# A twelve-stage decoder on one core: order of work in the odd slots of paired attention, key mask as a 32-row product, decay keys ahead of negations

## The edit

In the odd slots of paired attention (L0a, L0x, L2x) TensorE does the bank step, the values and the divisors first and the transposes last; VectorE empties the bank in slots 5 and 7 ahead of its copies of the transposes. ScalarE copies `xnT` between the two units of slot 4 and no longer behind them. The spread of the reciprocals over the 8 features of a head goes from VectorE to GpSimd. In L2x the key mask is added by products over 32 rows, with weights that have ones in the first row of each quarter and zeros elsewhere, in the same quarter of the array as the score product. In L3a GpSimd lays out the next keys ahead of the negations of a batch's first slot.

```diff
+            if key_mask:
+                then(nc.gpsimd.memset(first_rows[:], 1.0))
+                for j in range(QUADS):
+                    rows = first_rows[32 * j:32 * j + 32, :]
+                    then(nc.gpsimd.affine_select(out=rows, in_=rows, compare_op=ALU.is_ge, fill=0.0, base=0,
+                                                 pattern=[[0, S]], channel_multiplier=-1))
...
+                def repeated(g, a, b):
+                    pool.wait_ge(*r_steps.at(g, b + 1))
+                    nc.gpsimd.tensor_tensor(rrep[:, batch(b)].rearrange("p (h d) -> p h d", h=H),
+                                            rrec[:, b, :].unsqueeze(2).to_broadcast([128, H, HD]),
+                                            zero[:].unsqueeze(2).to_broadcast([128, H, HD]), ALU.add).then_inc(r_ready.sem, 1)
...
+                        if not (first and b < 2):
+                            repeated(*before(g, a, b, 2, G))
...
                         for j in quads:
-                            mm(S_BANK[j][:], lhsT=p.ident_bf[:], rhs=bias.unsqueeze(1).to_broadcast([128, PER, S]),
-                               start=True, stop=False)
+                            if key_mask:
+                                part = slice(32 * j, 32 * j + 32)
+                                mm(S_BANK[j][:], lhsT=first_rows[part, :], rhs=bias[part, :].unsqueeze(1).to_broadcast([32, PER, S]),
+                                   start=True, stop=False, tile_position=(32 * j, 0))
+                            else:
+                                mm(S_BANK[j][:], lhsT=p.ident_bf[:], rhs=bias.unsqueeze(1).to_broadcast([128, PER, S]),
+                                   start=True, stop=False)
...
# TensorE, slot k: turned(k) holds the transposes of slot k - 1
+                        if k % 2 == 0:
+                            turned(k)
                         if k == 3 and not first:
                             outputs(g - 1)
-                        if (steps or k < 1) and not (first and k < 1):
-                            h, ha, hk = before(g, a, k, 1, PAIRS)
-                            transposes(h, ha, 2 * hk, first)
-                            transposes(h, ha, 2 * hk + 1, first)
                         ... # bank step, values, divisors
+                        if k % 2 == 1:
+                            turned(k)
...
# ScalarE
+                            if u == 9 and not last:
+                                start(g + 1, 1 - a)
...
-                        if k == 4 and not last:
-                            start(g + 1, 1 - a)
...
# VectorE
-                    dve.wait_ge(*r_steps.at(g, b + 1))
-                    v.tensor_copy(rrep[:, batch(b)].rearrange("p (h d) -> p h d", h=H),
-                                  rrec[:, b, :].unsqueeze(2).to_broadcast([128, H, HD])).then_inc(r_ready.sem, 1)
...
+                        if not last and k in (5, 7):
+                            front(g + 1, 1 - a, RUNNING_STEPS[k - 4] + 1)
+                        copied(k)
...
-                            if k >= 5:
+                            if k == 6:
                                 front(g + 1, 1 - a, RUNNING_STEPS[k - 4] + 1)
...
# GpSimd, decay attention
                     for b in range(steps):
-                        negate(g, a, 2 * b)
                         ... # keys of batch b + 1
+                        negate(g, a, 2 * b)
                         negate(g, a, 2 * b + 1)
```

More of the change, by code:

```diff
@@ L469, in paired_attention16 @@
         scaled_mask = t("scaled_mask", [128, PER])
-        spare = t("spare", [128, 1])
+        spare, zero = t("spare", [128, 1]), t("zero", [128, 1])
         if masked:
             score_bias = t("score_bias", [128, 1 if causal else 2, 1 if causal else G, S], BF16)
+        if key_mask:
+            first_rows = t("first_rows", [128, S], BF16)
         if key_mask or where_mask:
@@ L490, in prepare @@
             then(nc.gpsimd.memset(spare[:], 0.0))
+            then(nc.gpsimd.memset(zero[:], 0.0))
             then(nc.gpsimd.memset(scaled_mask[:], scale))
@@ L505, in paired_attention16 @@
         norm = Norm(p, ctx, name)
-        prepared = 11 + 2 * causal
+        prepared = 12 + 2 * causal + 5 * key_mask
         FIRST_STEPS = (2, 3, 0, 1, 4) if cross else (0, 1, 2, 3, 4)
@@ L692, in pairs, with turned @@
                             front(g, a, step, True)
+                    def turned(k):
+                        if (steps or k < 1) and not (first and k < 1):
+                            h, ha, hk = before(g, a, k, 1, PAIRS)
+                            transposes(h, ha, 2 * hk, first)
+                            transposes(h, ha, 2 * hk + 1, first)
                     for k in range(steps or 4):
@@ L852, in pairs, with copied @@
                             front(g, a, step, True)
+                    def copied(k):
+                        if (steps or k < 1) and not (first and k < 1):
+                            h, ha, hk = before(g, a, k, 1, PAIRS)
+                            copy_out(h, ha, 2 * hk, first)
+                            copy_out(h, ha, 2 * hk + 1, first)
+                            if k % 2 == 0:
+                                reciprocals(h, hk // 2)
                     for k in range(steps or 5):
@@ L858, in pairs @@
                             divided(g - 1)
[L859 to L864, removed]
                         if k == 1 and not first and b_o:
```

## The computation

```python
x = x + attn_L0(norm(x), causal=True)                # L0a
x = x + xattn_L0(norm(x), ctx, where(mask, s, NEG))  # L0x: mask per query and key
...
x = x + xattn_L2(norm(x), ctx, key mask)             # L2x: one mask row of keys for each batch
...
x = x + attn_L3(norm(x))                             # L3a: scores times exp(-0.01 |i - j|)
# in each, per batch and head:
p = exp(s - max(s)); out = (p @ v) / sum(p)          # s is 128 x 128
```

## Baseline

| what | before |
|---|---|
| time, median of 3 | 2717.61 us |
| profiled execution: own time / span | 2717.35 / 2715.6 us |
| TensorE, VectorE, ScalarE, GpSimd busy | 80%, 76%, 57%, 27% |
| L0a, L0x, L2x, L3a: first to last | 40 to 284, 307 to 590, 1684 to 1931, 2063 to 2308 us |
| four exponentials and sums of a unit | about 1.4 us; 128 units a stage |
| spread of one batch's reciprocals on VectorE (`rrep`), L0a | 0.23 to 1.04 us, often 0.45 |
| ScalarE waiting for row maxima: L0a, L0x, L2x | 56.6, 85.7, 56.0 us |

### One profiled run, no edit

The page is one execution under the profiler, slowest core; times in us unless marked ns, Lnnn a source line. Parts: engine busy times, 40 slices in busy tenths (PEclk is TensorE's granted clock), DMA queues, the critical chain, the costliest instruction groups (busy, mean ns, idle before and its releaser), DMA issues. The chain is left out here.

```text
span 2715.6 us, 58012 instructions
## 1 busy us (share of the span) xinstructions
PE 2174.2 (80%) x16812; PEld 1390.2 (51%) x16812; DVE 2070.9 (76%) x6508; ACT 1549.9 (57%) x6701; POOL 723.4 (27%) x1042
## 2 busy tenths in 40 slices
PE   5999899989998976367804887999886988799935
PEld 2555455547775555257702443555443555466624
DVE  6888799988886768844735776888797999588777
ACT  4777566663333422033404997777546888466657
POOL 2111322310000000675766664111143222000022
PEclk9999899999998977578956998999987899899967
DMA  6400000000000004166711000000000000000000
GB/s 197 151 1 1 25 25 24 24 1 1 0 0 1 1 24 163 44 197 210 216 61 58 2 1 16 17 16 16 1 1 1 2 1 1 28 21 15 0 8 24
DMA packets 58490, 108.42 MB, mean 40 GB/s; under 512 B 11728, under 2 KB 15376, under 8 KB 58000
## 3 DMA queue, kind: packets, MB, share of 16 engines
q1 hardware_dynamic: 40848, 72.28, 8.0%
q0 software_dynamic: 8192, 16.79, 2.1%
q10 hardware_dynamic: 9216, 16.78, 1.6%
HBM read 61.77 MB, written 44.04 MB: 39 GB/s over the span
## 5 line engine op out<-in xcount | busy, mean ns | idle before, releaser
L741 ACT ACTIVATE L0x_probs<-bank,L0x_nmax 128x128 f32<-128x128 f32 x512 | 179.8, 377 | 86.5 <-DVE L0x_nmax L769 85.7
L741 ACT ACTIVATE L0a_probs<-bank,L0a_nmax 128x128 f32<-128x128 f32 x512 | 179.8, 378 | 61.0 <-DVE L0a_nmax L775 56.6
L741 ACT ACTIVATE L2x_probs<-bank,L2x_nmax 128x128 f32<-128x128 f32 x512 | 179.8, 378 | 58.4 <-DVE L2x_nmax L775 56.0
L1126 ACT ACTIVATE L3a_probs<-L3a_scored,L3a_nmax 128x128 f32<-128x128 f32 x512 | 197.5, 389 | 21.3 <-POOL L3a_nmax L963 13.5
L2473 ACT ACTIVATE L2a_probs<-bank,L2a_nmax 128x128 f32<-128x128 f32 x512 | 179.7, 424 | 24.1 <-DVE L2a_nmax L2516 18.7
L2390 POOL TENSOR_TENSOR L2a_vmask<-L2a_v,L2a_temperature 128x512 f32<-128x512 f32 x128 | 130.8, 1044 | 70.5 <-PE bank L2407 63.6
L1394 ACT ACTIVATE L0f_relu<-bank 128x512 f32<-128x512 f32 x128 | 75.7, 597 | 120.6 <-PE bank L1348 120.6
L1689 POOL DMA_INDIRECT slot_x<-L1f_xn_all,L1f_rows x128 | 123.6, 966 | 78.4 <-DVE L1f_rows L1905 39.7
L1699 POOL DMA_INDIRECT L1f_got<-slot_y,L1f_rows x128 | 122.3, 956 | 67.8 <-issue 37.5
L1357 PEld LDWEIGHTS bank<-w_L_ffn_W,L0f_h 128*128 128x128 f32 x1024 | 124.1, 192 | 29.7 <-issue 29.7
L2772 ACT ACTIVATE L3x_probs<-bank,L3x_nmax 128x128 f32<-128x128 f32 x256 | 90.8, 376 | 81.2 <-DVE L3x_nmax L2815 81.2
(11 more groups left out here) (678 smaller groups left out, 6189.5 us busy)
## 6 DMA issues: line engine op xcount, KB each, us to landing
slot_x<-zeros SPq DMA_DIRECT2D x64, 256.0 KB, 3.4
L1f_x_in<-slot_x SPq DMA_DIRECT2D x64, 256.0 KB, 3.6
slot_y<-L1f_y ACTq DMA_DIRECT2D x64, 256.0 KB, 2.9
L1f_keys_w<-L_ffn_keys SPq DMA_DIRECT2D x8, 512.0 KB, 9.5
L1f_values_w<-L_ffn_values SPq DMA_DIRECT2D x8, 512.0 KB, 10.2
x_res<-x SPq DMA_DIRECT2D x4, 512.0 KB, 5.8
w_L_ffn_W<-L_ffn_W SPq DMA_DIRECT2D x2, 1024.0 KB, 6.0
L0x_ctxT<-ctx_T SPq DMA_DIRECT2D x8, 256.0 KB, 2.9
```

Source lines behind the costliest of these rows:

```text
L741: done = nc.scalar.activation(probs[:, u % 4, batch(c)], S_BANK[j][:, batch(c)], ACT.Exp, bias=nmax[:, b, h:h + 1], accum_out=rsum[:, b, h ...
L1126: done = nc.scalar.activation(probs[:, u % 4, batch(c)], scored[:, u % 4, batch(c)], ACT.Exp, bias=nmax[:, b, h:h + 1], accum_out=rsum[:, ...
```

## Forecast, written ahead of the run

TensorE was taken to limit L0a and L2x, VectorE and TensorE L0x, VectorE L3a. From 2716 us, 7 + 9 + 20 + 5 - 2 = 39 us off gave 2679, range 2652 to 2704.

## On the chip

Change in run time: -1.6%.

The changed kernel takes 2670.63 us (median of 4, 2667.64 to 2682.23) against 2716.34 us before (median of 4): the medians differ by 46 us. The ratio of the two kernels is put at 0.9844, 95% interval 0.9824 to 0.9863, which stands for 37 to 48 us. The prediction was 2679 us.

The account below looks back on a forecast made before the run.

Parts of the forecast that it names:

- The spread of the reciprocals: Paired stages: moving 32 copies of some 0.45 us off VectorE, 14 us a stage, matters in L0x, within its 9 us.
- The order in the first self-attention: L0a, odd slots: bank step and values fill TensorE's idle time, at most 12.3 us; 7 us off counted.
- The masked cross-attention: L0x: filling TensorE's idle time of at most 22.3 us, with the moved spread included, takes 9 us off.
- The copy of x by ScalarE: Paired stages: the earlier copy only keeps the new order from stalling; no gain of its own counted.
- The key mask: L2x: 32-row mask products save about 0.3 us in 64 slots, 19 us; with 7 for the order, 20 counted.
- The decay keys: L3a: TensorE waits 22.9 us for keys, but VectorE leaves only 19 us; 5 us off counted.
- The longer preparation: Preparation made longer by the change: costs about 2 us.
- The way to be slower: Paired stages: later transposes delay row maxima 0.3 us in 84 slots, mask products run serially: about 2740; slower 0.03.

## Review

### Why the prediction was right, and where its terms were off

The kernel took 2670.6 us where 2679 was forecast with a range of 2652 to 2704. By the medians that is 46 us less where 39 were counted, and the interval of the ratio (37 to 48 us) holds both. The direction and the stages were right. Below them the account is mixed: the order of the slots was counted too low, the narrow mask too high, and that the two made up for each other in the second cross-attention is luck.

**The main cause of the gain.** In the three attention stages with paired slots, TensorE had stood idle in odd slots until ScalarE had finished the exponentials that it was to transpose. The new order gives it values and projections to do in that time. Its wait for exponentials fell from 12.4 to 2.3 us in the first self-attention, from 19.8 to 2.4 in the masked cross-attention and from 15.1 to 3.7 in the second. In mid-stage of the first self-attention it is busy 99.3% of the time and no longer 95.3%. With the order and its copy of x undone in the second cross-attention alone, all else kept, that stage took 239.7 us and not 227.0 (3.2 of this goes with a lower granted clock), and TensorE waited 25.6 us for exponentials again. The narrow mask comes next, with 7 us on top of the order.

**The order in the first self-attention: 7 us counted, 11 measured at like clock.** The forecast took 7 of the 12.3 us in which TensorE was idle and left its busy time as it was. The idle time was sized about right: 4.3 us of it were left, so 8.0 were filled. The step that failed is the busy time, which fell too, from 231.7 to 226.4 us. Some 2.8 us of this is the granted clock, as two executions of the old code had 231.9 and 229.1 us of work in the stage. The rest is work: the transposes of an odd slot had run in two halves of 0.65 and 0.66 us with the wait between them and now run as one of 1.09 us, and all transposes of the stage took 73.9 us with the old code and 70.3 with the new, both at full clock. The stage fell from 243.8 to 229.9 us, of which about 3 us is the granted clock at its start: 0.89 in the first 30 us before, 1.00 in the first 29 after. In executions of like granted clock the old code took 241.5 us and the new 229.9 (both 1.00 over the stage), or 243.8 and 232.9 (both 0.99): 11.6 and 10.9 us. The Trainium skill's "TensorE: Matmul & The Clock Gate", in "HAM oscillation — how this bites in real kernels", has idle gaps of TensorE lower its clock. Here both levels at the stage's start came with the same code (0.88 and 1.00 with the changed stage), so no run shows what chose between them.

**The masked cross-attention: 9 us counted, 8 measured at like clock, but not on the path that was forecast.** It took 269.6 us in the first profile of the changed kernel, at a granted clock of 0.99, and 273.9 in another execution of the same stage code at 0.97; before, it took 282.0 and 281.7 at 0.96. The forecast let 9 of TensorE's 22.3 us of idle time be filled. The wait for exponentials did go, but 19.4 us stayed idle in both executions of the new code: TensorE now waits 7.1 us for ScalarE's copy of x and for VectorE's copies out of the banks. What fell is TensorE's busy time, from 260.1 to 254.5 us at nearly the same clock, and VectorE's, from 262.7 to 252.

**The copy of x by ScalarE: counted as a helper, and that is what it is, but the whole gain of the order hangs on it.** With the copy put back behind slot 4 and all else kept (but for the mask of another stage), the first self-attention took 244.2 us and the masked cross-attention 281.1, nearly as before the change. TensorE then waited 1.55 us in each of seven groups, 10.9 in all, for x in the slot where the key projection stands ahead of the transposes; in the masked cross-attention it waited 16.9 us for it where the changed kernel has 7.1. With the early copy and the old order the stages took 240.8 and 279.1 us, with only the spread moved 240.5 and 276.6. After its first group, at full clock, the first self-attention took 209.4 us with only the spread moved, 211.6 with the early copy added, 210.4 with the order added, and 201.9 with both.

**The spread of the reciprocals.** The forecast gave it a share only in the masked cross-attention. Moved alone it took 5.4 us off that stage, 3.3 off the first self-attention and 0.5 off the second cross-attention, and the kernel took 0.9948 of its time (0.9925 to 0.9971). With order and narrow mask in place it is worth 5.7 us in the second cross-attention (232.7 without it; 4.7 after the stage's first group, at full clock). The forecast's reading that TensorE alone set the pace was too simple: the row maxima stand on VectorE's list, the exponentials wait for them and TensorE for the exponentials, so 14 us less on that list shortened the same chain. That this chain is the reason is read from the waits; no run moves the maxima alone.

**The key mask: the sum of 20 us for its stage was near (18.5 measured), the parts were not.** Of 19 us that the narrow mask should take off TensorE and 7 for the order, 20 were counted, as if the mask's were the larger part. The mask alone took 17.3 us off TensorE's busy time there (230.7 to 213.4), so two 32-row products of different quarters do run side by side. "TensorE: Matmul & The Clock Gate" of the Trainium skill says so in "Part 3: Packing small matmuls", and the trace agrees: mask and score products of a slot took 1.59 us before and 1.18 after. But the stage fell by 9.2 us only, since TensorE then waited 23.4 us for exponentials where it had waited 15.1. On top of order and spread the mask brought 7.0 us (234.0 to 227.0). The order, with all else in place, brought 12.7, or about 9.5 without what goes with the clock. So the mask's term was too large, the order's too small.

**The decay keys: 5 us counted, about 6 at like clock, 11.5 in the profile of the change.** Five executions with the new order of GpSimd took 231.9, 237.5, 234.2, 233.8 and 235.4 us, mean 234.6; three with the old took 243.4, 242.4 and 242.2, mean 242.7. The means are 8 us apart, but the old ones all had a granted clock of 0.89 and the new ones 0.89 to 0.93; the one at 0.89 took 237.5, 5 to 6 us less. Whether the order of the keys itself raised the clock in the others is not shown. TensorE's 22.9 us of waiting for keys are gone. VectorE is busy 96% of the stage now (223.5 of 232.3 us), so little more can come from this side.

**The longer preparation: 2 us counted.** Building the weight rows held VectorE's first normalisation for 2.27 us where it had been held 0.33, so 1.9. From the last exponential of the stage before to its first it took 21.8 us where it had taken 18.2. But it was 21.7 us in a kernel without those rows and 18.8 in one with them, so the rest is not theirs. It goes with TensorE's clock: in the five kernels where the way took 19.9 to 21.8 us, the first query product there took 2.07 to 2.08 us at a granted clock of 0.50 (1.2 GHz), and in the three where it took 18.2 to 18.8, 1.12 or 1.13 us at 1.00 (2.4 GHz).

**The way to be slower did not come true.** The fear was that later transposes would hold up VectorE's next row maxima. Transposes did come later: in the first self-attention VectorE waited 19.3 us for them where it had waited 1.4. But its wait for scores fell from 35.1 to 18.0 us. The wait had mostly moved, and TensorE was the busier engine.

What stays open: one profile for each kernel, in which identical stages differ by 2 to 6 us, in large part with the granted clock, does not tell whether the parts add up exactly. The timed kernels with only the order and its copy, only the spread, and only the mask and the keys are 11, 15 and 11 us below before (each with some 4 to 7 us either way), together 37, and the whole change gives 46 by the medians.

### What to carry to other kernels

When an in-order engine waits for another, move work in front of the wait, and then look for the producer of that work's input on the other engine's list. Here the order and that copy together took 7.5 us off the first self-attention (209.4 to 201.9 us after its first group, at full clock) and 9 to 10 off the second cross-attention; either of the two alone made the first self-attention 1.0 or 2.2 us longer. Price a saving of busy time by what ends the waits afterwards: 17 us less work on TensorE was worth 9 while it still had to wait for ScalarE. Read a stage's idle time in mid-stage (28.6 of 30.0 us busy before) to tell a wait from filling and draining. And before two profiles are compared stage by stage, set their granted clocks side by side: the same code took 229.9 and 232.9 us, and 269.6 and 273.9.

### What the runs showed of the hardware that was not expected

Moving the spread to GpSimd was not free for VectorE. Its normalisation of x in the masked cross-attention took 386 ns an instruction before and 636 after, and in the second cross-attention 333 and 414. It is not the spread itself that runs beside them: none of these normalisations overlaps one. GpSimd's layout of the keys now falls at the same time as 20 of the 32 in the masked cross-attention, where it fell on none before, and in the kernel with the spread alone it is 20 as well. In the second cross-attention the 22 that overlap nothing on GpSimd took 335 ns each, the 10 that do 587 ns. The groups of L0x, before and after:

```profile
L375 DVE TENSOR_SCALAR L0x_xn<-x_res,ln_scale,ln_shift 128x128 f32 (+1 forms) x28 | 9.1, 386 | 0.0
```

```profile
L375 DVE TENSOR_SCALAR L0x_xn<-x_res,ln_scale,ln_shift 128x128 f32 (+1 forms) x28 | 13.7, 636 | 0.0
```

In the kernel before, VectorE's spread copy itself took 0.23 us at its shortest and 1.04 us beside GpSimd's layout of the keys, which took 1.04 us. In the timeline of the first self-attention, kernel before:

```profile
134.72 1.04 POOL L576 TENSOR_TENSOR L0a_kmask<-L0a_kT,L0a_scaled_mask 128x512 f32<-128x512 f32 x1 [5.99 <-PE bank L612]
134.80 1.04 DVE L790 COPY L0a_rrep<-L0a_rrec 128x128 f32<-128x128 f32 x1
```

The Trainium skill's "SBUF — State Buffer", in "Terms", has VectorE and GpSimd share a pair of ports that one of them holds for a whole instruction. The trace is in line with it: the copy began 0.08 us after the layout and ended 0.08 us after it.

Code that the change does not touch came in two lengths: the channel attention of layer 2 took about 199 or about 203 us in eight profiles, the longer one in three of them: the changed kernel, the order alone and the spread alone. Its first group had a granted clock of 0.86 or 0.87 in these three and of 1.00 in the other five. A difference of 3 us in one profile of one stage says nothing here.
